# Two mixture stages: ScalarE takes a tile's hidden units before the next tile's tokens, VectorE the result sum right after the units

## The edit

In the loops that both mixtures share, two calls change places. On ScalarE `act_units(i - 2)` now stands ahead of `act_hi(i + 1)`. On VectorE `dve_result(i - 3)` now stands right behind `dve_units(i - 2)`, ahead of `dve_first(i - 1)` and `dve_lo(i + 1)`.

```diff
@@ Routed.act
         for i in range(self.NT + 2):
+            if 0 <= i - 2:
+                self.act_units(i - 2)
             if i + 1 < self.NT:
                 self.act_hi(i + 1)
-            if 0 <= i - 2:
-                self.act_units(i - 2)
             if i < self.NT:
                 self.act_first(i)
@@ Routed.dve
             if 0 <= i - 2 < self.NT:
                 self.dve_units(i - 2)
+            if 0 <= i - 3:
+                self.dve_result(i - 3)
             if 0 <= i - 1 < self.NT:
                 self.dve_first(i - 1)
             if i + 1 < self.NT:
                 self.dve_lo(i + 1)
-            if 0 <= i - 3:
-                self.dve_result(i - 3)
             if i == 1:
                 self.dve_positions()
```

## What the kernel has to compute

```python
# first layer: spiking units, 512 hidden, each expert
g = xf @ w1.T + bb1
h = silu(g) * (xf @ w3.T + bb3)
s = (h > THRESH)
y = s @ w2.T + bb2                       # weighed and summed over the two chosen experts
...
# third layer: gelu units, 512 hidden, each expert
h = gelu(einsum('btd,edh->bteh', x, W1) + b1)
y = einsum('bteh,ehd->bted', h, W2) + b2
out = einsum('bted,bte->btd', y, combine)
```

## Baseline

| what | us |
|---|---|
| median of 3 runs | 1281.04 (1277.91 to 1283.95) |
| the profiled execution's own time | 1271.35 |
| its span | 1270.0 |
| TensorE busy in the span | 918.9 (72%) |
| VectorE / ScalarE / GpSimd busy in the span | 660.5 / 397.5 / 481.6 |
| first mixture's tiles, stretch 262 to 384: TensorE busy, granted clock | 119.82 of 122.00, 1.00 |
| the same stretch: VectorE / ScalarE busy | 78.32 / 32.64 |
| second mixture's tiles, stretch 786 to 930: TensorE busy, granted clock | 114.88 of 144.00, 0.99 |
| the same stretch: VectorE / ScalarE busy | 53.88 / 50.46 |

### Its profile

The page is one execution under the profiler, slowest core; times in us unless marked ns, Lnnn a source line. Parts: engine busy times, 40 slices in busy tenths (PEclk is TensorE's granted clock), DMA queues, the critical chain, the costliest instruction groups (busy, mean ns, idle before and its releaser), DMA issues.

```text
span 1270.0 us, 22683 instructions
## 1 busy us (share of the span) xinstructions
PE 918.9 (72%) x8131; PEld 717.1 (56%) x8131; DVE 660.5 (52%) x1786; ACT 397.5 (31%) x737; POOL 481.6 (38%) x792
## 2 busy tenths in 40 slices
PE   2766674189991789995777735788727878888888
PEld 2554553178881567774655524666624666677655
DVE  3677645256664655533447452333346567662555
ACT  0343431032221223231343302333310344455412
POOL 4343432554424545325446344333246343310200
PEclk9988865589995799996788656999965788999999
DMA  5221100211113100002122001111111100000162
GB/s 175 72 62 32 52 10 10 81 42 45 44 34 111 29 9 17 1 1 80 54 60 60 13 9 32 35 37 34 30 34 48 35 25 21 20 15 3 40 209 94
DMA packets 48843, 57.59 MB, mean 45 GB/s; under 512 B 7008, under 2 KB 34688, under 8 KB 48352
## 3 DMA queue, kind: packets, MB, share of 16 engines
q1 hardware_dynamic: 43760, 45.65, 11.9%
q0 software_dynamic: 4544, 9.32, 3.1%
q10 hardware_dynamic: 432, 1.18, 0.2%
HBM read 42.02 MB, written 8.32 MB: 40 GB/s over the span
## 4 chain that ended last, share of the span: by engine, by line
PE 52%; DVE 17%; issue 10%; POOL 7%; ACT 6%; DMA 6%; SPq 2%; POOLq 1%; another core or an unknown queue 0%; ACTq 0%; DVEq 0%
PE banks L411 9%; PE banks L419 4%; DVE NM L481 4%; PE bank L432 4%; PE banks L174 3%; PE banks L176 3%; PE banks L175 3%; PE bank L1971 3%; PE bank L2080 2%; PE bank L180 2%; DMA QT<-NMT 2%; PE banks L1742 2%; ACT SUH L1955 2%; POOL BT L1319 2%; ACT EE L455 2%
## 5 line engine op out<-in xcount | busy, mean ns | idle before, releaser
L411 PE MATMUL banks<-KT,QT 31*128 31x128 f32 (+1 forms) x1280 | 167.8, 399 | 103.8 <-DVE NM L481 40.5
L481 DVE TENSOR_REDUCE NM<-banks 128x4 f32<-128x1024 f32 (+1 forms) x112 | 136.7, 1221 | 138.6 <-PE banks L411 138.1
L411 PEld LDWEIGHTS banks<-KT,QT 31*128 31x128 f32 x1280 | 118.2, 233 | 137.8 <-DVE NM L481 46.6
L455 ACT ACTIVATE EE<-banks 128x1024 f32<-128x1024 f32 x112 | 114.7, 1024 | 211.6 <-PE banks L419 206.1
L419 PE MATMUL banks<-QT,KT 32*128 32x128 f32 x1792 | 161.2, 324 | 10.0 <-DMA QT<-NMT 3.3
L419 PEld LDWEIGHTS banks<-QT,KT 32*128 32x128 f32 x1792 | 133.1, 220 | 14.2 <-issue 7.7
L1681 POOL DMA_INDIRECT XG<-xn,IDX x78 | 78.9, 1012 | 40.9 <-DVE IDX L1653 26.6
L1690 POOL TENSOR_SCALAR ONE<-CP,EC 128x128 fp32r<-128x128 f32 x78 | 29.3, 376 | 140.8 <-PE bank L1974 81.0
L2166 POOL DMA_INDIRECT GA<-ys,PI x64 | 68.3, 1068 | 31.7 <-issue 15.8
L432 PE MATMUL bank<-EE,VV 128*32 128x128 f32 x1792 | 78.5, 324 | 1.3 <-ACT EE L455 1.0
L1720 ACT CAST XH<-bank 128x128 fp32r<-128x128 f32 x78 | 20.8, 267 | 162.6 <-PE bank L1713 162.6
(11 more groups left out here) (368 smaller groups left out, 2317.5 us busy)
## 6 DMA issues: line engine op xcount, KB each, us to landing
RAW<-in_w SPq DMA_DIRECT2D x20, 512.0 KB
CBS<-cw SPq DMA_DIRECT2D x32, 256.0 KB, 3.5
ys<-Y SPq DMA_DIRECT2D x78, 64.0 KB, 1.5
RAW<-in_w SPq DMA_DIRECT2D x8, 352.0 KB
KT<-in_keys SPq DMA_DIRECT2D x8, 256.0 KB, 3.1
KT<-KQ SPq DMA_DIRECT2D x32, 64.0 KB, 1.9
QT<-KQ SPq DMA_DIRECT2D x32, 64.0 KB, 2.0
CTX<-in_ctx SPq DMA_DIRECT2D x3, 512.0 KB, 5.8
```

Of the source, the lines that this page charges most:

```text
L411: ins = pe.matmul(out, self.QT[r, b1 % 4, 128 * g:128 * g + 128], moving(r, 128 * g), start=True, stop=True)
L455: act.activation(self.EE[:, b % 2, 2 * p:2 * p + 2, :].rearrange("p i k -> p (i k)"), self.K.SB[:, :], ACT.Exp).then_inc(sig("ee").sem, 1)
L481: dve.tensor_reduce(out, src, AX.X, ALU.max, negate=True).then_inc(sig("m1").sem, 1)
```

## Measured

The edit saved 3.9% of the run time.

The kernel takes 1231.89 us (median of 10 runs, 1226.02 to 1233.20) where the kernel before takes 1281.41 us (median of 10 runs): 49.5 us less, a ratio of 0.9613 with a 95% interval of 0.9589 to 0.9638. The forecast was 1253 us with a range of 1244 to 1262: the direction was right, the size was not. Every ratio here leaves out the slow runs: one of 1273.25 us and one of 2136.92 us among the kernels tried, and two above 1287 us of the kernel before.

What follows compares the result with a forecast made beforehand. TensorE was taken to set the second mixture's pace except for one 0.76 us wait a tile; removing it, 27.3 us in 37 tiles, with nothing from the first mixture, gave 1253 us, between 1244 and 1262.

Steps and rivals of the forecast that it cites:

- the wait for the sum: Second mixture: TensorE's second product idles 0.76 us a tile until VectorE sums the previous tile's result, late through order alone.
- minus 27.3 us: Second mixture: TensorE reaches its next second product 0.76 us earlier, near 854.85, removing the wait of 27.3 us in 37 tiles.
- weight loads that need not restart: Possible small extra gain beyond the 27.3 us; no size was given.
- about 1 us of slack: Second mixture: the sum would be done near 853.8, TensorE's next second product reached near 854.85, so slack replaces the wait.
- the first mixture gains nothing: First mixture: TensorE is already busy for 119.82 of 122 us, so no gain.
- could become a new wait and give all back: First mixture: delayed gate product or low part waits 0.7 us in 39 tiles, 27 us, ending at 1281; same 0.04, slower 0.02.
- TensorE's clock would not fall: Both mixtures: clock at full level, the first holding it at 98% busy, so denser work should not lower it.

## Afterwards

### Why the time fell by 49.5 us and not by 28

The main cause, as measured: in the second mixture the old order made ScalarE copy a tile's units only after the next tile's tokens, which TensorE turns only after its previous second product. In the tile read, the units had been turned by 851.05 and were copied from 853.42 on. Units, subtraction, low part and sum thus stood in series behind that product, and TensorE's next second product waited for the sum. The loop took 3.79 us a tile. With both orders changed a tile takes 2.56 us, which is TensorE's own work, and the stage fell from 138.7 to 95.7 us. With ScalarE's order alone changed the kernel took 1245.6 us, and the stage gave 36.2 of these 43.0 us; with VectorE's alone it took 1269.2 us, and the stage gave 6.8.

The prediction, point by point:

- That the wait for the sum sets the tile, that the units' late place causes it, and that the change takes it away: right. The shown wait fell from 27.3 to 1.4 us.
- That TensorE would come to its next second product 0.76 us earlier, the idle time shown, so that the sum is minus 27.3 us: this step failed. It took the tile less its shown idle, 3.79 - 0.76 = 3.03 us, for TensorE's own time. TensorE's own time is 2.56 us. Of the missing 0.47 us a tile, 0.25 was the modelled end of the turning of the units, the matmuls ahead of the wait: they are booked as busy for 0.60 us, but the next matmul starts 0.35 us after their start where nothing holds it. Another 0.23 was a hole ahead of the first product, where TensorE's sequencer loads the number of the tile's expert into a register. Over the 37 tiles that had waited, 0.47 is 17.4 us, and 43.0 less the 25.9 us by which the shown wait fell is 17.1.
- That a little more would come from weight loads that need not restart: the more came, but not from there. The second product took 0.97 us from its first matmul to its last before (855.60 to 856.57) and 0.96 after (843.30 to 844.26).
- What the hole was, a run showed: with the expert's number loaded a tile ahead in the otherwise old kernel the hole closed from 0.26 to 0.03 us, the shown wait grew from 27.3 to 36.7 us, and neither the stage (138.7 to 138.5 us) nor the time changed (ratio 0.9979, 0.9943 to 1.0015). The loop was as long as ever, and what TensorE lost inside it elsewhere was waiting too, only not called so. That in the changed kernel the load is hidden because the sequencer is held at the wait no longer, or not as late, and issues ahead fits this, but was not tried by itself.
- That about 1 us of slack would replace the wait: 0.37 us did. The sum ends at 842.93 and the second product starts at 843.30. TensorE is 0.47 us a tile faster than was reckoned, and the sum was done 0.88 us behind the previous second product (842.05), where 0.7 was reckoned: the subtraction, which was to be out of the way by then, ran until 842.40.
- That the first mixture gains nothing, being 98% busy: nearly. It gave 1.7 us: the stage took 114.2 and 114.3 us in the two profiled kernels with VectorE's new order there, and 115.9 to 116.0 in the four with the old order and the expert's number loaded at its old place. By its size it was the same hole, 0.11 us on average in that stage before and 0.05 after. A busy share of 98% did not mean that nothing could be had: with the expert's number loaded a tile ahead the same stage took 111.9 us.
- That VectorE's gate product in the first mixture, moved behind the sum, could become a new wait and give all back: it did not; in the tile read it still ended 0.61 us before it was wanted, where 1.13 us had been left before.
- That TensorE's clock would not fall: right, the granted clock of the second mixture's stretch was 0.99 before and 1.00 after.

Most of what was missed could have been read before the change. The first mixture runs the same steps with hardly a wait, and there the second product starts 0.36 us after the turning of the units (332.11 to 332.47), as the timeline of the kernel before has it:

```profile
332.11 0.60 PE L180 MATMUL bank<-CP,TT 128*128 128x128 f32 x4
...
332.47 0.72 PE L1908 MATMUL bank<-W,ST 128*128 x4
...
333.14 0.27 PE L1713 MATMUL bank<-CP,XG 128*128 128x128 f32 x1
...
333.30 0.50 PE L1742 MATMUL banks<-W13H,XH 128*128 x1
```

In the second mixture it started 1.36 us after (854.24 to 855.60): 1.00 us a tile to be had, 37 us in 37 tiles, and not 27.3. The hole of the tile shown, 0.16 us against 0.26, gives 0.10 more, 41 us in all.

The Trainium skill, "Perfetto Trace Analysis", Identifying the Most-Contended Engine, holds that matmul busy time is no good measure of how near TensorE is to its limit, because its instructions are pipelined. The trace agrees: the same matmuls of the second mixture were booked with 114.88 us busy before and 97.96 us after.

What stays open: the traces place 44.7 us, the timed runs differ by 49.5. The profiled execution of before was 10 us under the median of its timed runs, and what lay outside the two mixtures took 1015.3 us in it and 1020 to 1030 us in the six others. The missing 5 us are of that size, but no run assigns them. The granted clock goes with them: over its span it was 0.837 in that profiled execution and 0.823 in that of the kernel after, and of 26 further runs of the kernel before the ten under 1277 us have 0.829 to 0.839, the thirteen above 1280 us 0.818 to 0.832. In both mixtures it was 0.99 to 1.00 in either profiled execution, so what differs between these two lies outside them.

### What to carry to other kernels

The idle time shown ahead of a matmul can understate what a loop over several engines costs TensorE (here 27.3 of 43 us): estimate its own time a tile from the spacing of starts at a place where the same steps run without a wait, not from the period less the shown idle. When a tile's period is a loop over engines, look for the step in it that was ready long before and stands in the queue behind one that was not; here the units waited behind the next tile's tokens, and moving that one call gave 36 of 43 us. Taking away only the wait that the profile names gives the distance to the next link: with a second PSUM bank for the result, and both orders as before, the stage gave 21.7 us of the 43.

### What the runs showed of the hardware

A load of a register from SBUF on TensorE's sequencer took 0.30 us, with 0.15 us of register work behind it. How much of that stood open as a hole between two matmuls went with how early the sum was done that the sequencer waits for ahead of the second product. From start to start the two matmuls around the load were 0.28 us apart where the sum was done some 0.14 us before the second product began (kernel before), 0.24 where it was some 0.2 us (ScalarE's order alone changed), and 0.06 where it was some 0.4 us (both changed), on average over 34 tiles of the second mixture. With the load a tile earlier they were 0.03 us apart although the sum was done only 0.14 us ahead. With a second PSUM bank for the result and the old orders, only 2.3 us of waits were shown in the second mixture's stage, and it still took 21.3 us longer than with both orders changed; the difference was booked as busy time of the matmuls ahead of the stall and as such holes (0.43 and 0.19 us in the tile read).
